# Score tile of the attention phases split into two PSUM tiles, with two maxima and two exponentials per row block

## The chip, the cores and the metric

One Trainium2 chip, 8 cores. Every core runs the same program on its own sequence of 2048 tokens. The metric is the device time in microseconds of the slowest core.

## The reference, cut to what matters

```python
x = L0_attn_hidden_states            # (8, 2048, 2048), one batch row for each core
xn = _layernorm(x)
x = x + _L0_attn_ref(xn) * _silu(_L0_ffn_ref(xn))
xn = _layernorm(x)
x = x + _L1_attn_ref(xn) * _silu(_L1_ffn_ref(xn))

def _L0_attn_ref(...):               # 16 heads of 128, causal
    scores = einsum('bhqd,bhkd->bhqk', q, k) * scale
    scores = where(causal, scores, finfo.min)
    attn = einsum('bhqk,bhkd->bhqd', softmax(scores), v)
    return attn @ w_o.T
def _L1_attn_ref(...):               # 16 query heads, one key and one value head, no mask
    attn = einsum('bhqk,bkd->bhqd', softmax(q @ k.T * SCALE), v)
    return attn @ o_w.T
```

The change lies in the two softmax attentions. The feed-forward parts are untouched.

## The kernel before, in words

The program is a sequence of phases, each closed by a barrier: layer norm, q/k/v projections, attention, output projection and feed-forward of layer 0, then the same of layer 1. Within a phase each engine gets its own list of instructions, written out by a Python function, and marks on semaphores tie the lists together. Each engine works its list strictly in the order written.

All VectorE, ScalarE and GpSimd instructions go through the class `_Fence` (from line 69). Before each instruction it puts a wait on that engine's own semaphore, up to the count of all instructions so far, so an instruction starts only when its predecessor on the same engine has finished. This is why line 86 stands beside nearly all VectorE (DVE) and ScalarE (ACT) instructions in the profile. `k.bump(..., mark=...)` names the count that an instruction reaches, `k.wt(engine, mark)` waits for it.

`phase_att(L)` (from line 566) handles 16 heads one after the other, and per head 16 blocks `qt` of 128 query rows. `nchf(qt)` says how many chunks of 512 keys a block needs: always 4 in layer 1, and 1, 1, 1, 1, 2, 2, ... 4 in the causal layer 0. For one block the work is:

- TensorE (PE): one 128x512 matmul for each chunk into the PSUM tile `SC` (2048 fp32 columns, line 621), after the exponential of the block before has read `SC`;
- VectorE: in layer 0 adds the mask to the last chunk, then takes the negated row maximum `negm` over all chunks (TENSOR_REDUCE), then waits for the exponential, takes the reciprocal `rz` of the row sum and scales the probabilities in `PSB` (TENSOR_SCALAR);
- ScalarE: the exponential of `SC + negm` into `PSB`, with the row sum in `zz` (ACTIVATE and ACTIVATION_READ_ACCUMULATOR), after the transposes of the block before have read `PSB`;
- TensorE: 128x128 transposes of `PSB` into the two halves of `PP` (line 592, function `transp`), which ScalarE copies into `PT` (function `ptevac`).

After four blocks `_att_pv` (line 696) multiplies the transposed probabilities with the values into `OT` (line 703): 16 matmuls in layer 1, and 4, 8, 12, 16 in layer 0. VectorE copies `OT` out (CAST). On TensorE the scores of block `qt` stand ahead of the transposes of block `qt - 1`, and `_att_pv` of a group of four stands behind both. On VectorE the scaling of a block stands ahead of the maximum of the next block, and the CAST of a group stands between them where `qt` is 4, 8 or 12. On ScalarE the copies of block `qt - 1` stand behind the exponential of block `qt`.

SyncE only loads the next heads' q and v in these phases, and GpSimd has nothing to do.

Of the kernel before, what the change touches and what calls it, by code (L numbers as in the profile page):

```python
# [9 lines left out]
F32 = mybir.dt.float32  # L10
BF16 = mybir.dt.bfloat16
I32 = mybir.dt.int32
AF = mybir.ActivationFunctionType
AX = mybir.AxisListType.X
# [3 lines left out]
NT = 16  # L18
# [75 lines left out]
class KB:  # L94
# [471 lines left out]
    def phase_att(self, L):  # L566
        k = self
        causal = (L == 0)
        QH = [k.Cp[:, 0:2048], k.Cp[:, 2048:4096]]
        VH = [k.Cp[:, 4096:6144], k.Cp[:, 6144:8192]]  # L570
        PSB = k.Cp[:, 8192:10240]
        PT = k.Cp[:, 10240:18432]
        negm = k.st1[:, 0:1]; zz = k.st1[:, 1:2]; rz = k.st1[:, 2:3]

        with self.nc.psum_tensor(f"SC{L}", [128, 2048], F32) as SC, \
             self.nc.psum_tensor(f"PP{L}", [128, 2048], BF16) as PP, \
             self.nc.psum_tensor(f"OT{L}", [128, 512], F32) as OT:
            pph = [PP[:, 0:1024], PP[:, 1024:2048]]

            def nchf(qt):  # L580
                return qt // 4 + 1 if causal else 4

            def transp(t, h, qt, ppq):
                nkb = nchf(qt) * 4
                k.wt(t, f"a{L}pn_{h}_{qt}")
                for b in range((nkb + 7) // 8):
                    half = b % 2
                    if half in ppq:
                        k.wt(t, ppq[half])
                    j0, j1 = b * 8, min(nkb, b * 8 + 8)  # L590
                    for j in range(j0, j1):
                        ins = t.transpose(pph[half][:, (j - j0) * 128:(j - j0 + 1) * 128],  # L592
                                          PSB[:, j * 128:(j + 1) * 128], k.ident[:])
                    k.bump(ins, "sT", mark=f"a{L}tpb_{h}_{qt}_{b}")
                    ppq[half] = f"a{L}pte_{h}_{qt}_{b}"
                k.marks[f"a{L}tp_{h}_{qt}"] = k.marks[f"a{L}tpb_{h}_{qt}_{(nkb-1)//8}"]

            def syncf(sy):
                for h in range(HEADS):
                    if h >= 2:  # L600
                        k.wt(sy, f"a{L}hdone_{h-2}")
                    sy.dma_start(out=QH[h % 2][:], in_=k.q_hb[h]).then_inc(k.sem(f"dq{h%2}"), 16)
                    c0 = h * 128 if L == 0 else 0
                    sy.dma_start(out=VH[h % 2][:].rearrange("p (n t) -> p n t", n=16),
                                 in_=k.v_hb.rearrange("n p t -> p n t")[:, :, c0:c0 + 128]
                                 ).then_inc(k.sem(f"dq{h%2}"), 16)
                    k.bump(None, f"dq{h%2}", 32, mark=f"a{L}qv_{h}")

            def tenf(t):
                ppq = {}  # L610
                for h in range(HEADS):
                    k.wt(t, f"a{L}qv_{h}")
                    for qt in range(NT):
                        nch = nchf(qt)
                        if qt > 0:
                            k.wt(t, f"a{L}exp_{h}_{qt-1}")
                        elif h > 0:
                            k.wt(t, f"a{L}exp_{h-1}_{NT-1}")
                        for c in range(nch):
                            kbase = h * 2048 if L == 0 else 0  # L620
                            ins = t.matmul(SC[:, c * 512:(c + 1) * 512],  # L621
                                           QH[h % 2][:, qt * 128:(qt + 1) * 128],
                                           k.Bp[:, kbase + c * 512: kbase + c * 512 + 512],
                                           start=True, stop=True)
                        k.bump(ins, "sT", mark=f"a{L}sc_{h}_{qt}")
                        if qt > 0:
                            transp(t, h, qt - 1, ppq)
                            if (qt - 1) % 4 == 3:
                                self._att_pv(t, L, h, (qt - 1) // 4, causal, VH, PT, OT)
                    transp(t, h, NT - 1, ppq)  # L630
                    self._att_pv(t, L, h, 3, causal, VH, PT, OT)

            def vecf(v):
                for h in range(HEADS):
                    for qt in range(NT):
                        nch = nchf(qt)
                        k.wt(v, f"a{L}sc_{h}_{qt}")
                        if causal:
                            off = qt % 4
                            v.tensor_tensor(SC[:, (nch - 1) * 512:nch * 512],  # L640
                                            SC[:, (nch - 1) * 512:nch * 512],
                                            k.msk()[:, off * 512:(off + 1) * 512], OP.add)
                        ins = v.tensor_reduce(negm, SC[:, 0:nch * 512], AX, OP.max, negate=True)
                        k.bump(ins, "sV", mark=f"a{L}negm_{h}_{qt}")
                        k.wt(v, f"a{L}exp_{h}_{qt}")
                        ins = v.reciprocal(rz, zz)
                        k.bump(ins, "sV", mark=f"a{L}rz_{h}_{qt}")
                        k.wt(v, f"a{L}rz_{h}_{qt}")
                        ins = v.tensor_scalar_mul(PSB[:, 0:nch * 512], PSB[:, 0:nch * 512], rz)
                        k.bump(ins, "sV", mark=f"a{L}pn_{h}_{qt}")  # L650
                        if qt % 4 == 0 and qt >= 4:
                            g = qt // 4 - 1
                            k.wt(v, f"a{L}pv_{h}_{g}")
                            ins = v.tensor_copy(k.A[:, h * 2048 + g * 512: h * 2048 + g * 512 + 512], OT[:])
                            k.bump(ins, "sV", mark=f"a{L}oev_{h}_{g}")
                    k.wt(v, f"a{L}pv_{h}_3")
                    ins = v.tensor_copy(k.A[:, h * 2048 + 3 * 512: h * 2048 + 3 * 512 + 512], OT[:])
                    k.bump(ins, "sV", mark=f"a{L}oev_{h}_3")
                    k.marks[f"a{L}hdone_{h}"] = k.marks[f"a{L}oev_{h}_3"]

            def ptevac(sc, h, qt):
                nkb = nchf(qt) * 4
                if qt % 4 == 0:
                    if qt > 0:
                        k.wt(sc, f"a{L}pv_{h}_{qt//4 - 1}")
                    elif h > 0:
                        k.wt(sc, f"a{L}pv_{h-1}_3")
                for b in range((nkb + 7) // 8):
                    k.wt(sc, f"a{L}tpb_{h}_{qt}_{b}")
                    j0, j1 = b * 8, min(nkb, b * 8 + 8)  # L670
                    dst = PT.rearrange("p (n t) -> p n t", n=16)[:, j0:j1,
                                                                 (qt % 4) * 128:(qt % 4) * 128 + 128]
                    src = pph[b % 2][:, 0:(j1 - j0) * 128].rearrange("p (n t) -> p n t", n=j1 - j0)
                    ins = sc.copy(dst, src)
                    k.bump(ins, "sS", mark=f"a{L}pte_{h}_{qt}_{b}")
                k.marks[f"a{L}ptall_{h}_{qt}"] = k.marks[f"a{L}pte_{h}_{qt}_{(nkb-1)//8}"]

            def scaf(sc):
                for h in range(HEADS):
                    for qt in range(NT):  # L680
                        nch = nchf(qt)
                        k.wt(sc, f"a{L}negm_{h}_{qt}")
                        if qt > 0:
                            k.wt(sc, f"a{L}tp_{h}_{qt-1}")
                        elif h > 0:
                            k.wt(sc, f"a{L}tp_{h-1}_{NT-1}")
                        ins = sc.activation(PSB[:, 0:nch * 512], SC[:, 0:nch * 512], AF.Exp,
                                            bias=negm, scale=1.0, accum_out=zz)
                        k.bump(ins, "sS", mark=f"a{L}exp_{h}_{qt}")
                        if qt > 0:  # L690
                            ptevac(sc, h, qt - 1)
                    ptevac(sc, h, NT - 1)

            self.phase(f"att{L}", {"tensor": tenf, "vector": vecf, "scalar": scaf, "sync": syncf})

    def _att_pv(self, t, L, h, g, causal, VH, PT, OT):
# [598 lines left out]
```

How the kernel before makes its waits and increments, by code:

```python
    def then_inc(self, *a, **kw):  # L52
        return self
# [27 lines left out]
        def f(*args, **kw):  # L81
            kb = self._kb
            sn = self._sname
            kb.sem(sn)
            self._eng.wait_ge(kb.sem_h[sn], kb.cnt.get(sn, 0))
            ins = real(*args, **kw)
            kb.cnt[sn] = kb.cnt.get(sn, 0) + 1
            if not isinstance(ins, _MockIns):
                ins.then_inc(kb.sem_h[sn], 1)
            return ins
# [20 lines left out]
    def bump(self, ins, n, amt=1, mark=None):  # L111
        if n in AUTOMAP:
            sn = AUTOMAP[n]
            self.sem(sn)
            v = self.cnt.get(sn, 0)
            if mark is not None:
                self.marks[mark] = (sn, v)
            return v
        self.sem(n)
        self.cnt[n] += amt
        if mark is not None:
            self.marks[mark] = (n, self.cnt[n])
        if ins is not None and not isinstance(ins, _MockIns):
            ins.then_inc(self.sem_h[n], amt)
        return self.cnt[n]
# [1 line left out]
    def wt(self, eng, mark):  # L127
        got = self.marks.get(mark)
        if got is None:
            if self.mock:
                return
            raise KeyError(f"unresolved mark {mark}")
        n, v = got
        eng.wait_ge(self.sem(n), v)
# [1 line left out]
    def wtv(self, eng, n, v):  # L136
        eng.wait_ge(self.sem(n), v)
# [166 lines left out]
            def syncf(sy):  # L304
# [14 lines left out]
                    if L == 1:  # L319
                        k.wt(sy, f"ln{L}x1_{i}")
                        sy.dma_start(out=k.x1_h[i], in_=XF[i % 2][:]).then_inc(k.sem("st"), 16)
                        k.bump(None, "st", 16)
```

## Time and profile before

| | |
|---|---|
| median of the two timed runs | 12048.83 us (12025.86 and 12071.81) |
| the profiled execution | 11688.41 us |
| its span, slowest core (core 3) | 11686.7 us |
| spans of the eight cores | 11662.9 to 11686.7 us |
| busy PE, DVE, ACT, share of the span | 62%, 32%, 23% |
| attention of layer 0, about | 1269 to 3028 us of the span |
| attention of layer 1, about | 6732 to 8939 us of the span |

All times below are of the profiled execution on core 3. PE is the matmul part of TensorE and PEld its weight loads. In a timeline the first column is the start and the second the duration in us, and a bracket at the end tells the idle time of the engine ahead of the row and what ended it. PEclk is the clock granted to TensorE as a share of full speed. In lists of waits the two numbers behind the colon are the total in us and the number of times.

### The profile page before, as it was taken

To read this page: it belongs to the slowest core of one execution; us is meant where nothing else is said; L and a number is where in the kernel's file an instruction comes from. 1 tells how busy PE (TensorE), PEld (TensorE's weight loads), DVE (VectorE), ACT (ScalarE), POOL (GpSimd) and SP (SyncE) were. 2 spreads that over 40 slices of the span, in tenths; PEclk is the share of its full clock that TensorE was granted. 3 is DMA by queue.
4 is the path that set the end of the run, shared out by engine and by line. 5 is a ranking of instruction groups with operands and counts; after the bars stand their busy time and mean duration, and the time that the engine had idled before them with its cause. 6 is when DMAs were issued, how large, how long until landed. Compare 5 with 4: busy or idle time off the path is not lost. (4 is left out here: it accounts for less than half of the span.)

```text
span 11686.7 us, 101792 instructions; the slowest of 8 cores (11662.9 to 11686.7 us)
## 1 busy us (share of the span) xinstructions
PE 7210.2 (62%) x35408; PEld 3457.3 (30%) x35408; DVE 3725.4 (32%) x5016; ACT 2678.8 (23%) x3690; POOL 134.9 (1%) x233
## 2 busy tenths in 40 slices
PE   1299544444679997192640845555555799997790
PEld 0144222222234443141320322222222344443340
DVE  4421344444224445707212233333332111110002
ACT  2200243334101112202112044444442000000000
POOL 0000000000000000000000000000000000000000
PEclk9999766566789998595875967777777899998995
DMA  1133100000242321141333300000001222223444
GB/s 49 47 65 54 29 11 11 8 11 8 45 92 54 63 53 43 32 82 42 61 96 125 75 13 11 8 8 8 8 8 36 76 49 54 49 54 86 105 81 174
DMA packets 426151, 580.66 MB, mean 50 GB/s; under 512 B 257200, under 2 KB 347312, under 8 KB 401456
## 3 DMA queue, kind: packets, MB, share of 16 engines
q0 software_dynamic: 75216, 237.39, 12.0%
q1 hardware_dynamic: 350432, 336.77, 9.1%
q8 instruction: 291, 4.77, 0.2%
q14 instruction: 212, 1.74, 0.1%
HBM read 655.71 MB, written 155.71 MB: 69 GB/s over the span
## 5 line engine op out<-in xcount | busy, mean ns | idle before, releaser
L621 PE MATMUL SC<-P 128*128 128x512 bf16 x1664 | 683.4, 544 | 1307.2 <-ACT P L86 1279.4
L86 ACT ACTIVATE P<-SC,st 128x2048 bf16<-128x2048 f32 (+3 forms) x512 | 843.4, 1647 | 2107.3 <-DVE st L86 2107.2
L86 DVE TENSOR_TENSOR P<-P 128x512 f32<-128x512 f32 (+6 forms) x700 | 691.6, 988 | 1683.0 <-DMA P<-g_hb 1611.2
L86 DVE TENSOR_REDUCE st<-SC 128x1 f32<-128x2048 f32 (+3 forms) x512 | 968.4, 1891 | 210.9 <-PE SC L621 174.4
L703 PE MATMUL OT<-P 128*128 128x512 bf16 x1664 | 610.9, 544 | 565.9 <-ACT P L86 484.7
L488 PE MATMUL QP<-P 128*128 128x512 bf16 x4224 | 919.4, 380 | 24.3 <-DMA P<-wqk 13.0
L86 ACT COPY P<-PP 128x1024 bf16<-128x1024 bf16 (+1 forms) x896 | 852.3, 951 | 93.1 <-PE PP L592 15.6
L592 PE MATMUL PP<-identS,P 128*128 128x128 bf16 x6656 | 717.9, 288 | 196.5 <-DVE P L86 187.2
L592 PEld LDWEIGHTS PP<-identS,P 128*128 128x128 bf16 x6656 | 634.8, 133 | 471.9 <-issue 448.3
L1082 PE MATMUL F1G<-P 128*128 128x512 bf16 x2816 | 624.5, 383 | 175.9 <-DVE P L86 117.1
L1172 PE MATMUL F1D<-P 128*128 128x512 bf16 x2816 | 617.5, 381 | 112.8 <-SPq L1137 112.8
L816 PE MATMUL F0P<-P 128*128 128x512 bf16 x2816 | 638.0, 380 | 68.5 <-DMA P<-w 68.5
L820 PE MATMUL F0P<-P 128*128 128x512 bf16 x2816 | 636.5, 379 | 0.0
L621 PEld LDWEIGHTS SC<-P 128*128 128x128 bf16 x1664 | 168.6, 115 | 1580.5 <-issue 1528.4
L995 PE MATMUL F0D<-P 128*128 128x512 bf16 x2816 | 617.0, 381 | 3.7 <-ACT P L86 3.7
L1088 PE MATMUL F1U<-P 128*128 128x512 bf16 x2816 | 615.0, 379 | 0.0
L488 PEld LDWEIGHTS QP<-P 128*128 128x128 bf16 x4224 | 413.6, 98 | 523.0 <-issue 31.4
L437 PE MATMUL TP<-identS,P 128*128 128x128 bf16 x512 | 59.7, 309 | 753.1 <-ACT P L86 753.1
L730 PE MATMUL WOP<-P 128*128 128x512 bf16 x2048 | 447.4, 382 | 106.1 <-POOLq L719 106.1
L86 DVE TENSOR_SCALAR P<-F1U,us_s 128x2048 f32<-128x2048 f32 x44 | 103.4, 2350 | 1201.8 <-PE F1U L1088 1201.8
L703 PEld LDWEIGHTS OT<-P 128*128 128x128 bf16 x1664 | 205.4, 129 | 929.7 <-issue 890.8
L982 PE MATMUL F0T<-identS,P 128*128 128x128 bf16 x704 | 103.0, 300 | 609.9 <-DVE P L86 609.9
(78 smaller groups left out, 5276.9 us busy)
## 6 DMA issues: line engine op xcount, KB each, us to landing
P<-w POOLq DMA_DIRECT2D x22, 2048.0 KB, 27.5
P<-w2p POOLq DMA_DIRECT2D x32, 1408.0 KB, 10.7
P<-wgu POOLq DMA_DIRECT2D x44, 1024.0 KB, 9.6
P<-wd POOLq DMA_DIRECT2D x32, 1408.0 KB, 10.6
P<-x SPq DMA_DIRECT2D x32, 1024.0 KB, 5.0
gn_hb<-P SPq DMA_DIRECT2D x176, 128.0 KB, 1.7
P<-gn_hb SPq DMA_DIRECT2D x176, 128.0 KB, 2.1
hf_h<-P SPq DMA_DIRECT2D x44, 512.0 KB, 6.2
```

Source lines behind the costliest of these rows:

```text
L86: ins = real(*args, **kw)
L488: ins = t.matmul(pq, WS[n % 2][:, ht * 128:(ht + 1) * 128], k.A[:, ht * 2048 + tc * 512: ht * 2048 + tc * 512 + 512], start=(ht == 0), sto ...
L592: ins = t.transpose(pph[half][:, (j - j0) * 128:(j - j0 + 1) * 128], PSB[:, j * 128:(j + 1) * 128], k.ident[:])
L621: ins = t.matmul(SC[:, c * 512:(c + 1) * 512], QH[h % 2][:, qt * 128:(qt + 1) * 128], k.Bp[:, kbase + c * 512: kbase + c * 512 + 512], sta ...
L703: ins = t.matmul(OT[:], VH[h % 2][:, kt * 128:(kt + 1) * 128], PT[:, kt * 512:(kt + 1) * 512], start=(kt == 0), stop=(kt == ktn - 1))
L730: ins = t.matmul(pq, k.A[:, hd * 2048 + ts * 128: hd * 2048 + ts * 128 + 128], k.Bp[:, hd * 2048 + ec * 512: hd * 2048 + ec * 512 + 512], ...
L816: t.matmul(X1[pp], k.Bp[:, ht * 2048 + tt * 128: ht * 2048 + tt * 128 + 128], W1S[fc % 2][:, ht * 512:(ht + 1) * 512], start=(ht == 0), st ...
L820: ins = t.matmul(X3[pp], k.Bp[:, ht * 2048 + tt * 128: ht * 2048 + tt * 128 + 128], W3S[fc % 2][:, ht * 512:(ht + 1) * 512], start=(ht == ...
L995: ins = t.matmul(DN[:, half * 1024 + tc * 512: half * 1024 + tc * 512 + 512], W2L[nn % 2][:, ft * 128:(ft + 1) * 128], iq2[ft][:, tc * 512 ...
L1082: t.matmul(GP[:, tc * 512:(tc + 1) * 512], WG[ft % 4][:, ht * 128:(ht + 1) * 128], k.Bp[:, ht * 2048 + tc * 512: ht * 2048 + tc * 512 + 51 ...
L1088: ins = t.matmul(UP[:, tc * 512:(tc + 1) * 512], WU[ft % 4][:, ht * 128:(ht + 1) * 128], k.Bp[:, ht * 2048 + tc * 512: ht * 2048 + tc * 51 ...
L1172: ins = t.matmul(DN[:, half * 1024 + tc * 512: half * 1024 + tc * 512 + 512], WD[nn % 2][:, ft * 128:(ft + 1) * 128], hfm[ft][:, tc * 512: ...
```

## The change

`SC` becomes two PSUM tiles `SCA` and `SCB` of 1024 columns each. The first `ha = (n + 1) // 2` of the `n` chunks go to `SCA`, the other `hb = n - ha` to `SCB`. With one chunk there is no second half. TensorE waits for the exponential of `SCA` ahead of the next block's first half, and for that of `SCB` ahead of the second half. VectorE takes a maximum of each half and joins them with a minimum of the negated values, or copies the one value where there is one half. ScalarE takes an exponential of each half with the joint maximum and a row sum of each, and VectorE adds the two sums, or copies the one, ahead of the reciprocal. Nothing else in the lists is moved.

```diff
-        negm = k.st1[:, 0:1]; zz = k.st1[:, 1:2]; rz = k.st1[:, 2:3]
-
-        with self.nc.psum_tensor(f"SC{L}", [128, 2048], F32) as SC, \
+        negma = k.st1[:, 0:1]; negmb = k.st1[:, 1:2]; negm = k.st1[:, 2:3]
+        za = k.st1[:, 3:4]; zb = k.st1[:, 4:5]; zs = k.st1[:, 5:6]; rz = k.st1[:, 6:7]
...
+        def haf(qt):
+            n = nchf(qt)
+            return (n + 1) // 2, n - (n + 1) // 2
+
+        with self.nc.psum_tensor(f"SCA{L}", [128, 1024], F32) as SCA, \
+             self.nc.psum_tensor(f"SCB{L}", [128, 1024], F32) as SCB, \
...
             def tenf(t):
...
-                        if qt > 0:
-                            k.wt(t, f"a{L}exp_{h}_{qt-1}")
-                        elif h > 0:
-                            k.wt(t, f"a{L}exp_{h-1}_{NT-1}")
-                        for c in range(nch):
-                            kbase = h * 2048 if L == 0 else 0
-                            ins = t.matmul(SC[:, c * 512:(c + 1) * 512],
+                        ha, hb = haf(qt)
+                        kbase = h * 2048 if L == 0 else 0
+                        if lastA is not None:
+                            k.wt(t, lastA)
+                        for c in range(ha):
+                            ins = t.matmul(SCA[:, c * 512:(c + 1) * 512],
                                            QH[h % 2][:, qt * 128:(qt + 1) * 128],
                                            k.Bp[:, kbase + c * 512: kbase + c * 512 + 512],
                                            start=True, stop=True)
-                        k.bump(ins, "sT", mark=f"a{L}sc_{h}_{qt}")
+                        k.bump(ins, "sT", mark=f"a{L}scA_{h}_{qt}")
+                        lastA = f"a{L}expA_{h}_{qt}"
+                        if hb:
+                            if lastB is not None:
+                                k.wt(t, lastB)
+                            for c in range(ha, ha + hb):
+                                ins = t.matmul(SCB[:, (c - ha) * 512:(c - ha + 1) * 512],
...
+                            k.bump(ins, "sT", mark=f"a{L}scB_{h}_{qt}")
+                            lastB = f"a{L}expB_{h}_{qt}"
...
-                        ins = v.tensor_reduce(negm, SC[:, 0:nch * 512], AX, OP.max, negate=True)
-                        k.bump(ins, "sV", mark=f"a{L}negm_{h}_{qt}")
-                        k.wt(v, f"a{L}exp_{h}_{qt}")
-                        ins = v.reciprocal(rz, zz)
+                        ins = v.tensor_reduce(negma, SCA[:, 0:ha * 512], AX, OP.max, negate=True)
+                        k.bump(ins, "sV", mark=f"a{L}negA_{h}_{qt}")
+                        if hb:
+                            k.wt(v, f"a{L}scB_{h}_{qt}")
...
+                            ins = v.tensor_reduce(negmb, SCB[:, 0:hb * 512], AX, OP.max, negate=True)
+                            k.bump(ins, "sV", mark=f"a{L}negB_{h}_{qt}")
+                            k.wt(v, f"a{L}negB_{h}_{qt}")
+                            ins = v.tensor_tensor(negm, negma, negmb, OP.min)
+                        else:
+                            k.wt(v, f"a{L}negA_{h}_{qt}")
+                            ins = v.tensor_copy(negm, negma)
+                        k.bump(ins, "sV", mark=f"a{L}neg_{h}_{qt}")
+                        if hb:
+                            k.wt(v, f"a{L}expB_{h}_{qt}")
+                            ins = v.tensor_tensor(zs, za, zb, OP.add)
+                        else:
+                            k.wt(v, f"a{L}expA_{h}_{qt}")
+                            ins = v.tensor_copy(zs, za)
+                        k.bump(ins, "sV")
+                        k.wtv(v, "sVa", k.cnt["sVa"])
+                        ins = v.reciprocal(rz, zs)
...
-                        k.wt(sc, f"a{L}negm_{h}_{qt}")
+                        ha, hb = haf(qt)
+                        k.wt(sc, f"a{L}neg_{h}_{qt}")
...
-                        ins = sc.activation(PSB[:, 0:nch * 512], SC[:, 0:nch * 512], AF.Exp,
-                                            bias=negm, scale=1.0, accum_out=zz)
-                        k.bump(ins, "sS", mark=f"a{L}exp_{h}_{qt}")
+                        ins = sc.activation(PSB[:, 0:ha * 512], SCA[:, 0:ha * 512], AF.Exp,
+                                            bias=negm, scale=1.0, accum_out=za)
+                        k.bump(ins, "sS", mark=f"a{L}expA_{h}_{qt}")
+                        if hb:
+                            ins = sc.activation(PSB[:, ha * 512:(ha + hb) * 512],
+                                                SCB[:, 0:hb * 512], AF.Exp,
+                                                bias=negm, scale=1.0, accum_out=zb)
+                            k.bump(ins, "sS", mark=f"a{L}expB_{h}_{qt}")
```

In the rows of the order below, `sT`, `sVa` and `sSa` are the semaphores of TensorE, VectorE and ScalarE, and P16 and st1 are the tiles that hold `PSB`, `PT` and the row statistics. First VectorE in layer 1, from the maximum of one block to that of the next, before:

```order
L86 TENSOR_REDUCE st1<-SC1 128x1 [waits sT,sVa]
L86 RECIPROCAL st1<-st1 128x1 [waits sSa,sVa]
L86 TENSOR_SCALAR P16<-P16,st1 128x2048 [waits sVa]
L86 TENSOR_REDUCE st1<-SC1 128x1 [waits sT,sVa]
L86 RECIPROCAL st1<-st1 128x1 [waits sSa,sVa]
```

And the same stretch after:

```order
L86 TENSOR_REDUCE st1<-SCA1 128x1 [waits sT,sVa]
L86 TENSOR_REDUCE st1<-SCB1 128x1 [waits sT,sVa]
L86 TENSOR_TENSOR st1<-st1 128x1 [waits sVa]
L86 TENSOR_TENSOR st1<-st1 128x1 [waits sSa,sVa]
L86 RECIPROCAL st1<-st1 128x1 [waits sVa]
L86 TENSOR_SCALAR P16<-P16,st1 128x2048 [waits sVa]
L86 TENSOR_REDUCE st1<-SCA1 128x1 [waits sT,sVa]
```

Three instructions have become six: a second maximum, the minimum of the two, and the sum of the two row sums, which now is the one that waits for ScalarE. The next block's first maximum still stands behind the scaling.

ScalarE in layer 1, one block and the start of the next, before:

```order
L86 ACTIVATE P16,st1<-SC1,st1 128x2048 [waits sVa,sT,sSa]
L86 COPY P16<-PP1 128x8x128 [waits sT,sSa] x2
L86 ACTIVATE P16,st1<-SC1,st1 128x2048 [waits sVa,sT,sSa]
L86 COPY P16<-PP1 128x8x128 [waits sT,sSa] x2
L86 ACTIVATE P16,st1<-SC1,st1 128x2048 [waits sVa,sT,sSa]
```

And after:

```order
L86 ACTIVATE P16,st1<-SCA1,st1 128x1024 [waits sVa,sT,sSa]
L86 ACTIVATE P16,st1<-SCB1,st1 128x1024 [waits sSa]
L86 COPY P16<-PP1 128x8x128 [waits sT,sSa] x2
L86 ACTIVATE P16,st1<-SCA1,st1 128x1024 [waits sVa,sT,sSa]
L86 ACTIVATE P16,st1<-SCB1,st1 128x1024 [waits sSa]
```

Each exponential has become two, both ahead of the copies. TensorE in layer 1, from the last transposes of one block over the next scores, after (before, the four score matmuls stood together behind one wait for ScalarE):

```order
L627 MATMUL SCA1<-P16 128x512 [waits sSa]
L627 MATMUL SCA1<-P16 128x512
L637 MATMUL SCB1<-P16 128x512 [waits sSa]
L637 MATMUL SCB1<-P16 128x512
L598 MATMUL PP1<-identS,P16 128x128 [waits sVa,sSa]
```

The second pair has a wait of its own, and the transposes stay behind both pairs.

## Rows read from the trace of the kernel before

**Rows 1.** Busy time by stretch, the attention phases of layers 0 and 1

```profile
core 3: us, PE busy (x) PEld busy (x) DVE busy (x) ACT busy (x) POOL busy (x), PEclk, DMA share, GB/s
1269.00:3017.00 1748.00, 763.58 (x3808) 379.48 (x3808) 787.14 (x1085) 694.21 (x892) 0.00 (x0) 0.61 0.04 9
6725.00:8935.00 2210.00, 1148.22 (x6135) 624.93 (x6136) 864.97 (x831) 1046.46 (x1025) 0.00 (x0) 0.70 0.03 8
```

**Rows 2.** Waits, 6740 to 8930 us (attention of layer 1)

```profile
ACT P L86 <- DVE st L86: 1096.8, 255, 10.5
...
DVE st L86 <- PE SC L621: 157.3, 199, 1.3
PE PP L592 <- DVE P L86: 72.9, 26, 5.0
```

**Rows 3.** Waits, 1270 to 3017 us (attention of layer 0)

```profile
DVE SC L86 <- PE SC L621: 106.3, 138, 15.9
```

**Rows 4.** Timeline of one block in the attention of layer 1

```profile
7508.58 1.97 ACT L86 ACTIVATE P<-SC,st 128x2048 bf16<-128x2048 f32 x1 [2.48 <-DVE st L86]
7510.44 0.19 ACT L86 ACTIVATION_READ_ACCUMULATOR P<-SC,st 128x1 f32 x1
7510.72 2.11 ACT L86 COPY P<-PP 128x1024 bf16<-128x1024 bf16 x2
...
7510.78 1.87 PE L621 MATMUL SC<-P 128*128 128x512 bf16 x4 [3.26 <-ACT P L86]
7510.80 0.16 DVE L86 RECIPROCAL st<-st 128x1 f32<-128x1 f32 x1 [2.43 <-ACT P L86]
7511.14 0.76 DVE L86 TENSOR_SCALAR P<-P,st 128x2048 bf16<-128x2048 bf16 x1 [0.18 <-DVE st L86]
...
7512.44 1.86 PE L592 MATMUL PP<-identS,P 128*128 128x128 bf16 x16
...
7512.82 2.29 DVE L86 TENSOR_REDUCE st<-SC 128x1 f32<-128x2048 f32 x1 [0.92 <-PE SC L621]
7515.31 1.97 ACT L86 ACTIVATE P<-SC,st 128x2048 bf16<-128x2048 f32 x1 [2.48 <-DVE st L86]
```

**Rows 5.** Groups by shape in 1269 to 3017 us: maxima of four widths

```profile
L86 DVE TENSOR_REDUCE st<-SC 128x1 f32<-128x2048 f32 x64 | 146.7, 2292 | 7.0 <-DVE SC L86 0.5
...
L86 DVE TENSOR_REDUCE st<-SC 128x1 f32<-128x1536 f32 x64 | 112.5, 1758 | 7.0 <-DVE SC L86 0.5
...
L86 DVE TENSOR_REDUCE st<-SC 128x1 f32<-128x1024 f32 x64 | 78.4, 1224 | 7.0 <-DVE SC L86 0.5
...
L86 DVE TENSOR_REDUCE st<-SC 128x1 f32<-128x512 f32 x64 | 44.3, 692 | 6.6
```

**Rows 6.** Timeline, layer 0: exponentials of 512 and of 1024 columns

```profile
1277.05 0.69 ACT L86 ACTIVATE P<-SC,st 128x512 bf16<-128x512 f32 x1 [2.67 <-DVE st L86]
1277.64 0.19 ACT L86 ACTIVATION_READ_ACCUMULATOR P<-SC,st 128x1 f32 x1
...
2184.76 1.11 ACT L86 ACTIVATE P<-SC,st 128x1024 bf16<-128x1024 f32 x1 [2.46 <-DVE st L86]
2185.77 0.19 ACT L86 ACTIVATION_READ_ACCUMULATOR P<-SC,st 128x1 f32 x1
```

**Rows 7.** Timeline of the first layer norm: small operations in a chain on VectorE

```profile
23.82 0.15 DVE L86 TENSOR_SCALAR st<-st 128x1 f32<-128x1 f32 x1 [0.17 <-DVE st L86]
24.08 0.16 DVE L86 RECIPROCAL st<-st 128x1 f32<-128x1 f32 x1
24.42 0.15 DVE L86 TENSOR_SCALAR st<-st 128x1 f32<-128x1 f32 x1 [0.17 <-DVE st L86]
```

**Rows 8.** Timeline, layer 0: a reciprocal that starts late behind its exponential

```profile
1281.08 0.19 ACT L86 ACTIVATION_READ_ACCUMULATOR P<-SC,st 128x1 f32 x1
...
1281.80 0.16 DVE L86 RECIPROCAL st<-st 128x1 f32<-128x1 f32 x1 [1.50 <-ACT P L86]
```

**Rows 9.** Matmuls into OT by stretch, the two attention phases

```profile
core 3: us, PE busy (x) PEld busy (x) DVE busy (x), PEclk, DMA share, GB/s
1269.00:3017.00 1748.00, 235.38 (x624) 75.85 (x624) 43.57 (x63) 0.61 0.04 9
6725.00:8935.00 2210.00, 367.05 (x1015) 126.67 (x1016) 43.56 (x63) 0.70 0.03 8
```

More of the change, by code:

```diff
@@ L572, in phase_att, with nchf @@
         PT = k.Cp[:, 10240:18432]
-        negm = k.st1[:, 0:1]; zz = k.st1[:, 1:2]; rz = k.st1[:, 2:3]
-        with self.nc.psum_tensor(f"SC{L}", [128, 2048], F32) as SC, \
+        negma = k.st1[:, 0:1]; negmb = k.st1[:, 1:2]; negm = k.st1[:, 2:3]
+        za = k.st1[:, 3:4]; zb = k.st1[:, 4:5]; zs = k.st1[:, 5:6]; rz = k.st1[:, 6:7]
+        def nchf(qt):
+            return qt // 4 + 1 if causal else 4
+        def haf(qt):
[3 more added lines that the diff above has]
+             self.nc.psum_tensor(f"SCB{L}", [128, 1024], F32) as SCB, \
              self.nc.psum_tensor(f"PP{L}", [128, 2048], BF16) as PP, \
@@ L578, in phase_att @@
             pph = [PP[:, 0:1024], PP[:, 1024:2048]]
-            def nchf(qt):
-                return qt // 4 + 1 if causal else 4
             def transp(t, h, qt, ppq):
@@ L610, in tenf @@
                 ppq = {}
+                lastA = None
+                lastB = None
                 for h in range(HEADS):
@@ L613, in tenf @@
                     for qt in range(NT):
-                        nch = nchf(qt)
-                        if qt > 0:
-                            k.wt(t, f"a{L}exp_{h}_{qt-1}")
-                        elif h > 0:
-                            k.wt(t, f"a{L}exp_{h-1}_{NT-1}")
-                        for c in range(nch):
-                            kbase = h * 2048 if L == 0 else 0
-                            ins = t.matmul(SC[:, c * 512:(c + 1) * 512],
+                        ha, hb = haf(qt)
[4 more added lines that the diff above has]
+                            ins = t.matmul(SCA[:, c * 512:(c + 1) * 512],
                                            QH[h % 2][:, qt * 128:(qt + 1) * 128],
@@ L624, in tenf @@
                                            start=True, stop=True)
-                        k.bump(ins, "sT", mark=f"a{L}sc_{h}_{qt}")
+                        k.bump(ins, "sT", mark=f"a{L}scA_{h}_{qt}")
[5 more added lines that the diff above has]
+                                ins = t.matmul(SCB[:, (c - ha) * 512:(c - ha + 1) * 512],
+                                               QH[h % 2][:, qt * 128:(qt + 1) * 128],
+                                               k.Bp[:, kbase + c * 512: kbase + c * 512 + 512],
+                                               start=True, stop=True)
+                            k.bump(ins, "sT", mark=f"a{L}scB_{h}_{qt}")
+                            lastB = f"a{L}expB_{h}_{qt}"
                         if qt > 0:
@@ L636, in vecf @@
                         nch = nchf(qt)
[L637 to L641, printed above, removed]
-                                            k.msk()[:, off * 512:(off + 1) * 512], OP.add)
-                        ins = v.tensor_reduce(negm, SC[:, 0:nch * 512], AX, OP.max, negate=True)
@@ L644, in vecf @@
-                        k.bump(ins, "sV", mark=f"a{L}negm_{h}_{qt}")
-                        k.wt(v, f"a{L}exp_{h}_{qt}")
-                        ins = v.reciprocal(rz, zz)
+                        ha, hb = haf(qt)
+                        off = qt % 4
+                        k.wt(v, f"a{L}scA_{h}_{qt}")
+                        if causal and hb == 0:
+                            v.tensor_tensor(SCA[:, (ha - 1) * 512:ha * 512],
+                                            SCA[:, (ha - 1) * 512:ha * 512],
+                                            k.msk()[:, off * 512:(off + 1) * 512], OP.add)
@@ new lines, in vecf @@
+                        ins = v.tensor_reduce(negma, SCA[:, 0:ha * 512], AX, OP.max, negate=True)
+                        k.bump(ins, "sV", mark=f"a{L}negA_{h}_{qt}")
+                        if hb:
+                            k.wt(v, f"a{L}scB_{h}_{qt}")
+                            if causal:
+                                v.tensor_tensor(SCB[:, (hb - 1) * 512:hb * 512],
+                                                SCB[:, (hb - 1) * 512:hb * 512],
+                                                k.msk()[:, off * 512:(off + 1) * 512], OP.add)
+                            ins = v.tensor_reduce(negmb, SCB[:, 0:hb * 512], AX, OP.max, negate=True)
[5 more added lines that the diff above has]
+                            ins = v.tensor_copy(negm, negma)
@@ L680, in scaf @@
                     for qt in range(NT):
-                        nch = nchf(qt)
-                        k.wt(sc, f"a{L}negm_{h}_{qt}")
+                        ha, hb = haf(qt)
+                        k.wt(sc, f"a{L}neg_{h}_{qt}")
                         if qt > 0:
```

## The prediction, made before the changed kernel ran

> **What bounds the kernel now.** I read the busy time by stretch first. The change touches only the two attention phases, 1748 and 2210 us of the span, and no engine is full there: in the first PE is busy 764 us, DVE 787, ACT 694, in the second 1148, 865 and 1046 [rows 1]. So something serial sets the time. The list of waits says which: in layer 1 ScalarE waits 1096.8 us for VectorE's statistics, 255 times, which is every exponential but one [rows 2]. The timeline of one block then shows the ring [rows 4]: exponential at 7508.58, its row sum read by 7510.63 (7510.44 + 0.19), scores on PE from 7510.78, maximum on VectorE from 7512.82 for 2.29, next exponential at 7515.31. That is 6.73 us for a block: 2.05 exponential, 2.19 until the maximum starts, 2.29 maximum, 0.20 to the exponential. The reciprocal and the scaling (7510.80 to 7511.90) lie beside the scores: VectorE then stands idle 0.92 for the scores. The transposes (7512.44, 1.86 long) lie beside the maximum. So the score matmuls are on the ring, and the change takes them off it. The questions are what is late next, and what the halves cost.
>
> **What is late next.** After the change the first scores start behind the first exponential and are done early, the second pair starts behind the second exponential and, at 0.43 us a matmul (the four took 1.87), is ready about 1.2 us after it. But VectorE works in order, and the next block's first maximum stands behind the sum, the reciprocal and the scaling, which wait for the second exponential. So the early scores wait for VectorE. The new ring is second exponential end, sum, reciprocal, scaling, maximum, maximum, minimum, exponential, exponential: VectorE and ScalarE in turn, nothing beside them. Queued behind VectorE's new wait for the exponential are the scaling (TensorE's transposes wait for it) and the next maxima (ScalarE waits for them).
>
> **The terms, each price from a row.**
>
> (a) Minimum, or copy where there is one half, between the last maximum and the exponential: 512 blocks. A small VectorE operation after an explicit wait for its predecessor costs 0.34 us: start at 24.08, the next one at 24.42, of which 0.16 are the operation and 0.18 the wait [rows 7]; reciprocal to scaling in the ring is the same 0.34 [rows 4]. 512 x 0.34 = +174.
>
> (b) Exponential in two. 2048 columns take 2.05 to the end of the row sum [rows 4], 1024 take 1.20, 512 take 0.78 [rows 6]. The next ACT instruction starts 0.09 later (7510.63 to 7510.72). Two halves of 1024 are 1.20 + 0.09 + 1.20 = 2.49, and two of 512 are 1.65 against 1.20: 0.45 more each time. Layer 1 has 256 such blocks, layer 0 has 192 (its 64 blocks with one chunk stay whole). 448 x 0.45 = +202.
>
> (c) Maximum in two. 2 x 1.224 + 0.10 between them - 2.292 = 0.26; 1.224 + 0.692 + 0.10 - 1.758 = 0.26; 2 x 0.692 + 0.10 - 1.224 = 0.26 [rows 5]; the 0.10 is the gap of a VectorE operation without an explicit wait (24.08 - 23.82 - 0.15) [rows 7]. 448 x 0.26 = +116.
>
> (d) The wait for scores goes. VectorE idled for them 157.3 us in layer 1 (199 times) and 106.3 in layer 0 (138 times), the latter with one wait of 15.9 at the phase's start that stays [rows 2, 3]. Of each of these about 0.10 is the gap that any operation has. So -(157.3 - 19.9) - (90.4 - 13.7) = -137 - 77 = -214.
>
> (e) The sum of the row sums is on the path now, ahead of the reciprocal, at the price of (a), in the 12 blocks per head and phase behind which no OT matmuls stand: 384 x 0.34 = +131. In the three blocks at qt 4, 8 and 12 it is hidden: VectorE there waits for OT anyway, which starts behind ScalarE's copies. At (f) the head's last block the transposes wait for the scaling (TensorE waited 72.9 us in 26 long waits for that [rows 2]), so it shows again: 32 x 0.34 = +11.
>
> TensorE issues the same matmuls. It starts its second pair behind a wait of its own, and the transposes queued behind that pair are released at the scaling's end, about 1.6 us after the exponential, later than the pair is done. They then have the two maxima, 2.5 us, as cover against 1.86 of work. If that cover fell, TensorE would be back in the ring, but there is 0.7 to spare and the minimum behind it. No DMA issue and no SyncE or GpSimd instruction moves.
>
> Sum: 174 + 202 + 116 - 214 + 131 + 11 = +420 us. For one plain block of layer 1: 6.73 becomes 2.49 + 1.70 (0.17 + 0.34 + 0.34 + 0.75 + 0.10) + 2.55 + 0.34 + 0.20 = 7.28, although the wait for the scores is gone.
>
> On the profiled execution 11688.4 + 420 = 12108, or 3.6% more. The median of the timed runs, 12048.8, lies 3.1% above the profiled execution, and nothing in the trace says why. All the terms but (d) are of VectorE and ScalarE, so I carry the 420 over as it is: 12469. If the runs of the changed kernel come in like the profiled execution, they would read 12108, so the range has to reach down to there.
>
> **Bounds.** A small operation costs at least 0.26, if it were as one without an explicit wait [rows 7], and at most about 0.69, if each started as late as the reciprocal at 1281.80, 0.53 behind the sum's end where the plain case is 0.17 [rows 8]. For 512 + 416 of them that is -74 to +325. I take 0.34: rows 4 and 7 both show it for this very sequence. The OT matmuls run at a mixed clock: 0.61 and 0.70 of full on the mean over the phases, their busy time 235 and 367 us [rows 9]. 1664 of them at 0.427 are 710 us, at 0.213 they are 354; they are now at about 602, so a changed clock could move the time by about -250 to +108. I take 0, since the pause ahead of each group stays.
>
> **Rivals.**
>
> 1. TensorE's clock rises. The score matmuls spread over the block and the pauses on TensorE get shorter, the OT groups run at full clock throughout (2.4 GHz), and -250 is gained: +170, or 1.5%, no measurable change. It decides once three quarters of that gain come. For it: the granted clock does reach full level within these groups now. Against it: the block gets longer with the same matmuls, and the pause ahead of OT, during ScalarE's copies, is untouched. The granted clock of 0.61 and 0.70 [rows 1] shows it at the half level, 1.2 GHz, for more than half of these phases. The Trainium skill ("TensorE: Matmul & The Clock Gate", "HAM oscillation — how this bites in real kernels") says that bursts with pauses between them keep falling back to half clock, which goes with the rows.
>
> 2. The change does what its two tiles suggest: VectorE takes the first maximum during the second exponential. That would hide 1.22 + 0.10 in 336 blocks with two halves (192 in layer 1, 144 in layer 0), 443 us: 420 - 443 = -23, no change, on the other side of my forecast. It needs the maximum ahead of the wait for the exponential in VectorE's list, and there it stands behind it. The Trainium skill ("Perfetto Trace Analysis", "Optimizing Scalar/DVE Operations") speaks for this rival: where these engines aren't saturated but cause bubbles elsewhere, breaking instructions up may let work finish sooner. By the rows it only helps if the piece can start sooner.
>
> 3. The halves cost only their durations, without gaps: 960 x 0.16 + 448 x (0.156 + 0.35) - 214 = +166, or 1.4%, no measurable change. For it: busy time alone, if one reads only the durations of the groups. Against it: the fence puts a full wait between any two, and rows 4 and 7 show the gaps. The Trainium skill ("Perfetto Trace Analysis", "Optimizing Scalar/DVE Operations") gives about 60 ns of overhead per instruction for VectorE in SBUF, 125 in PSUM, and 51 for ScalarE in PSUM; an estimate from these is 448 x 0.176 + 960 x 0.06 - 214 = -77. The trace does not agree: its rows show two to nine times that where every instruction waits for the one before.
>
> 4. Many of the new waits end late, as in rows 8. If all did: 420 + 325 = +745, or 6.4%. Such late starts are rare now, so a few us are likelier.
>
> **How the numbers follow.** My forecast 0.91, rival 1 0.03, rival 2 0.02, rival 3 0.01, rival 4 0.03. A measurement of this kernel tells about 2% from no change, 234 us here. Forecast and rival 4 are slower: 0.94. Rivals 1, 2 and 3 lie within 2%, 0.05 with what scatter adds, and 0.01 is left for faster. Within the forecast the lower price of small operations still gives +346, or 3.0%. The range: from the sum on the profiled execution less a little, 12080, to the sum on the median plus 60 for late waits and OT groups at the lower clock, 12530. With a base that is known it would be no wider than 12395 to 12530.
>
> **What would show it.** Blocks of layer 1 in 7.28 us instead of 6.73; VectorE's wait for scores (157.3) down to nearly its gaps; the first TENSOR_REDUCE right behind the TENSOR_SCALAR by 0.10; exponentials of 1024 columns 1.29 apart; the minimum 0.18 behind the second maximum; the attention phases longer by about 200 us each (layer 0 217, layer 1 202) and all others the same. It is wrong if a first maximum starts before the second exponential ends, if small operations take other than 0.34, or if the OT groups change their mean length.

## The result and the profile after

| | before | after |
|---|---|---|
| timed runs, median | 12008.57 us (10 runs) | 12275.32 us (11 runs) |
| profiled execution | 11688.41 us | 12127.77 us |
| its span, slowest core | 11686.7 us | 12126.2 us |
| attention of layer 0 | 1754.1 us | 1977.8 us |
| attention of layer 1 | 2200.4 us | 2399.5 us |
| all the rest of the span | 7732.2 us | 7748.9 us |

The changed kernel is slower: the ratio is 1.0357, with a 95% interval from 1.023 to 1.0483. That ratio is of the fast executions alone, while the table's medians are of all executions, with those in which one die or both ran slower, and lie 2.2% apart (267 us). The lower end of the interval is not far above the 2% that can be told from no change, so the size of the effect is read from the attention phases.

The attention rows count from the start of a phase's first exponential to the end of its last OT matmul, on the core with the longest span. The phases outside attention, which no kernel here changes, vary by some hundreds of us between executions, and TensorE's granted clock varies with them: in the profiled execution of the kernel before they took 7723 us (median of the eight cores) at 0.88 of full clock, in one of the experiments below 8169 us at 0.82 to 0.84. The attention phases agree from core to core: within 3 us before, and within 11 us in layer 0 and 2 us in layer 1 after. So the experiments are compared by the attention phases, each on one profiled execution.

The busy time by stretch, of the changed kernel, answers to [rows 1]:

```profile
core 7: us, PE busy (x) PEld busy (x) DVE busy (x) ACT busy (x) POOL busy (x), PEclk, DMA share, GB/s
1269.00:3251.00 1982.00, 824.18 (x3840) 379.63 (x3840) 899.68 (x1791) 765.62 (x1281) 0.00 (x0) 0.58 0.04 8
6941.00:9348.00 2407.00, 1233.92 (x6144) 590.97 (x6144) 987.48 (x1600) 1136.11 (x1537) 0.00 (x0) 0.59 0.03 7
```

[rows 1] stop some us short of the phases' ends. With their windows drawn out to 3029 and 8941 us VectorE is busy 788.75 and 865.66 us before, ScalarE 698.58 and 1046.46. So VectorE executes some 700 and 770 instructions more than before and is busy 111 and 122 us longer; ScalarE is busy 67 and 90 us longer. That is 178 and 211 us more of work, nearly all on the ring, and 77 and 137 us of waiting for scores went. The phases grew by 224 and 199 us, so about 123 and 125 us more lie in no busy time: they are gaps between instructions. The granted clock fell from 0.70 to 0.59 in layer 1.

The timeline of one plain block of layer 1, after, answers to [rows 4]:

```profile
7706.87 1.11 ACT L86 ACTIVATE P<-SCA,st 128x1024 bf16<-128x1024 f32 x1 [4.79 <-DVE st L86]
7707.88 0.19 ACT L86 ACTIVATION_READ_ACCUMULATOR P<-SCA,st 128x1 f32 x1
7708.17 1.11 ACT L86 ACTIVATE P<-SCB,st 128x1024 bf16<-128x1024 f32 x1
...
7708.22 1.01 PE L627 MATMUL SCA<-P 128*128 128x512 bf16 x2 [2.34 <-ACT P L86]
7709.18 0.19 ACT L86 ACTIVATION_READ_ACCUMULATOR P<-SCB,st 128x1 f32 x1
...
7709.51 1.01 PE L637 MATMUL SCB<-P 128*128 128x512 bf16 x2 [0.29 <-ACT P L86]
7709.54 0.16 DVE L86 TENSOR_TENSOR st<-st 128x1 f32<-128x1 f32 x1 [2.88 <-ACT P L86]
7709.87 0.16 DVE L86 RECIPROCAL st<-st 128x1 f32<-128x1 f32 x1 [0.17 <-DVE st L86]
7710.21 0.75 DVE L86 TENSOR_SCALAR P<-P,st 128x2048 bf16<-128x2048 bf16 x1 [0.17 <-DVE st L86]
7711.07 1.22 DVE L86 TENSOR_REDUCE st<-SCA 128x1 f32<-128x1024 f32 x1
...
7712.40 1.23 DVE L86 TENSOR_REDUCE st<-SCB 128x1 f32<-128x1024 f32 x1
7714.15 0.16 DVE L86 TENSOR_TENSOR st<-st 128x1 f32<-128x1 f32 x1 [0.53 <-DVE st L86]
```

The exponentials start 1.30 apart. The sum of row sums starts 0.17 behind the second one's end (7709.37), the reciprocal 0.33 later, the scaling 0.34 later, and the first maximum 0.11 behind the scaling's end, with no wait for scores: those of the first half were done at 7709.23, those of the second at 7710.52. The last line's minimum starts late (0.53), as 8 of the 256 do in layer 1; the plain case is 0.17. The ring before this one, from 7699.58 to 7706.87, took 7.29 us against 6.73 before.

The waits in layer 1 after the change (6956 to 9345 us), against [rows 2]:

```profile
ACT P L86 <- DVE st L86: 1177.8, 255, 10.9
DVE st L86 <- ACT P L86: 739.2, 255, 3.2
...
PE PP L598 <- DVE P L86: 213.6, 199, 5.9
DVE st L86 <- DVE st L86: 91.5, 509, 0.5
```

VectorE's wait for score matmuls, 157.3 us before, has no row of its own any more. In its place stand 91.5 us in which VectorE waits for itself, ahead of minimum and reciprocal, 509 times 0.18, which is a wait that the fence and the marks make. ScalarE waits for VectorE longer than before. TensorE's transposes, which used to find their input ready, now wait for the scaling in 199 of 255 blocks (26 before): only half of the score matmuls is left behind the second exponential (done at 7710.52 above), and the scaling, with the sum ahead of it, ends at 7710.96.

The matmuls into OT, against [rows 9]:

```profile
core 7: us, PE busy (x) PEld busy (x) DVE busy (x), PEclk, DMA share, GB/s
1269.00:3251.00 1982.00, 249.75 (x640) 79.36 (x640) 43.59 (x63) 0.58 0.04 8
6941.00:9348.00 2407.00, 368.29 (x1024) 128.26 (x1024) 43.91 (x64) 0.59 0.03 7
```

They are 10 us longer in layer 0 (240 before, with the 16 matmuls that [rows 9] cut off) and much the same in layer 1 (370.5 before, with the 9 of 1024 that [rows 9] lack).

### The profile page after: what moved, and what is told of

Same layout as the page of the kernel before. It is cut to its first block and busy times, and to the rows that moved or that the text cites. A ratio compares the mean times of both kernels' runs of the same rounds, so it can differ in the third digit from the quotient of the medians.

```text
span 12126.2 us, 107998 instructions; the slowest of 8 cores (12067.6 to 12126.2 us)
## 1 busy us (share of the span) xinstructions
PE 7348.1 (61%) x35408; PEld 3419.7 (28%) x35408; DVE 3959.7 (33%) x6488; ACT 2834.7 (23%) x4586; POOL 135.0 (1%) x233
## 5 line engine op out<-in xcount | busy, mean ns | idle before, releaser
L627 PE MATMUL SCA<-P 128*128 128x512 bf16 x896 | 410.8, 541 | 1174.7 <-ACT P L86 1146.4
L86 ACT ACTIVATE P<-SCA,st 128x1024 bf16<-128x1024 f32 (+1 forms) x512 | 515.4, 1007 | 2318.4 <-DVE st L86 2318.4
L86 DVE TENSOR_TENSOR st<-st 128x1 f32<-128x1 f32 x928 | 148.1, 160 | 1331.5 <-ACT P L86 1213.7
L86 DVE TENSOR_REDUCE st<-SCA 128x1 f32<-128x1024 f32 (+1 forms) x512 | 558.8, 1091 | 70.5 <-PE SCA L627 16.4
L86 DVE TENSOR_REDUCE st<-SCB 128x1 f32<-128x1024 f32 (+1 forms) x448 | 480.6, 1073 | 49.0 <-DVE SCB L86 3.7
```

Of the source, the lines that this page charges most:

```text
L86: ins = real(*args, **kw)
L627: ins = t.matmul(SCA[:, c * 512:(c + 1) * 512], QH[h % 2][:, qt * 128:(qt + 1) * 128], k.Bp[:, kbase + c * 512: kbase + c * 512 + 512], st ...
```

## The experiments

For each kernel the attention phases of layer 0 and layer 1 are given (medians of the eight cores) with their sum; the kernel before has 1753.9 + 2200.4 = 3954, the changed kernel 1980.2 + 2399.2 = 4379.

**The early scores undone.** All scores of a block wait for the last exponential of the block before.

```diff
-                        if lastA is not None:
-                            k.wt(t, lastA)
+                        if last is not None:
+                            k.wt(t, last)
...
-                            if lastB is not None:
-                                k.wt(t, lastB)
```

> The changed kernel with one part undone: all scores of a block wait for the last exponential of the block before, so no score matmul starts early. My theory (the next block's first maximum waits for sum, reciprocal and scaling, 1.70 us behind the exponential, while the first two scores are done 1.33 us behind it and the other two by 2.2, before the second maximum at 3.03): nothing changes, span within 15 us of the changed kernel's 12126. Rival (the early start is what removed the 214 us of waits): up to +214, about 12340.

Measured: 1977.2 + 2399.6 = 4377, 3 us less than the changed kernel; span 12107.5. My theory held. The timeline of a plain block of layer 1:

```profile
7722.99 0.19 ACT L86 ACTIVATION_READ_ACCUMULATOR P<-SCB,st 128x1 f32 x1
...
7723.33 1.01 PE L626 MATMUL SCA<-P 128*128 128x512 bf16 x2 [3.72 <-ACT P L86]
...
7724.02 0.75 DVE L86 TENSOR_SCALAR P<-P,st 128x2048 bf16<-128x2048 bf16 x1 [0.18 <-DVE st L86]
7724.13 1.06 PE L634 MATMUL SCB<-P 128*128 128x512 bf16 x2
...
7724.88 1.23 DVE L86 TENSOR_REDUCE st<-SCA 128x1 f32<-128x1024 f32 x1
```

The scores of the first half start only behind the second exponential, and are still done (7724.34) before the scaling ends (7724.77). The second half is done at 7725.19, ahead of its own maximum. So the two exponentials, whose purpose is to let scores start early, buy nothing here.

**One maximum over a joint tile.** One tile `SC`, one TENSOR_REDUCE and no minimum; two exponentials, early scores and the sum stay. (Where the number of chunks in the first half grows, in layer 0, the first scores wait for both exponentials.)

```diff
-                        ins = v.tensor_reduce(negma, SCA[:, 0:ha * 512], AX, OP.max, negate=True)
...
-                            ins = v.tensor_tensor(negm, negma, negmb, OP.min)
+                        ins = v.tensor_reduce(negm, SC[:, 0:nch * 512], AX, OP.max, negate=True)
```

> The changed kernel with one score tile and one maximum over it; the two exponentials, the early first scores and the sum of the row sums stay. Terms (a) minimum 512 x 0.34 = 174 and (c) second maximum 448 x 0.26 = 116 go: 12126 - 290 = 11836, or +150 over the kernel before. A rival that the halves cost only durations (0.16 and 0.156) gives -152: 11974.

Measured: 1858.0 + 2237.3 = 4095, 284 us less than the changed kernel, where (a) + (c) gave 290. About 11 of the 284 are OT groups that ran shorter in layer 1 (353 us against 365). Its span, 12101.3, is not the 11836 that I expected: the phases outside attention took 7974 us in this execution (median of the cores), 248 more than in the changed kernel's, at a granted clock of 0.85 against 0.88. The attention phases decide here, and they say that the gaps belong to the price.

**The next block's first maximum ahead of the wait for the exponential.** Rival 2 made real, in VectorE's list, except where OT matmuls stand between.

```diff
                         k.bump(ins, "sV", mark=f"a{L}neg_{h}_{qt}")
+                        if early(qt):
+                            maxa(h, qt + 1)
                         if hb:
                             k.wt(v, f"a{L}expB_{h}_{qt}")
```

> The changed kernel with the first maximum of the next block put ahead of VectorE's wait for the second exponential, where no OT group stands between (rival 2 of the prediction made real). Rival 2 as it was priced: -443 us, 11683. Now, from the trace after: the first scores start 0.15 behind the first exponential and take 1.01, so they are ready just when the second exponential ends; the maximum then holds up the scaling and with it the transposes, which end late. Theory: no gain, 0 to +100 us, about 12190.

Measured: 1988.3 + 2445.9 = 4434, 55 us more than the changed kernel. The waits of layer 1 in it (7080 to 9520 us):

```profile
ACT P L86 <- DVE st L86: 638.6, 63, 10.8
...
ACT P L86 <- PE PP L598: 597.2, 208, 5.2
DVE st L86 <- PE SCA L627: 575.1, 192, 4.0
```

VectorE now waits for the first scores 192 times, and in 208 blocks ScalarE is released not by the statistics but by the transposes, which stand behind the delayed scaling. The plain block became 7.56 us. So even with the order that the two tiles suggest there was no overlap to win: in the timeline of the changed kernel the first pair of scores ends at 7709.23 and the second exponential, with its row sum, at 7709.37. That holds at the half level of TensorE's clock, where the pair takes 1.01 us; no run shows this order with plain blocks at the full level.

**One more small operation.** A copy of the joint maximum between minimum and exponential, 512 times.

```diff
+                        k.bump(ins, "sV")
+                        k.wtv(v, "sVa", k.cnt["sVa"])
+                        ins = v.tensor_copy(negn, negm)
...
-                                            bias=negm, scale=1.0, accum_out=za)
+                                            bias=negn, scale=1.0, accum_out=za)
```

> The changed kernel with one more VectorE operation on one column (a copy of the joint maximum) between the minimum and the exponential, 512 times. If such an operation costs 0.34 us on the ring: +174, about 12300. If it costs only its duration of 0.16: +82, about 12208.

Measured: 2070.7 + 2459.2 = 4530, 151 us more than the changed kernel, nearer to 174 than to 82. In plain blocks of layer 1 the mean is 7.67 us against 7.34, 0.33 each, much as priced. The rest of the way to 174 was given back by the OT groups, which took 341 us in layer 1 instead of 365 (means over the cores), since more of their matmuls followed each other by 0.22 us instead of 0.43.

**Only the maximum split, in the kernel before.** One exponential and no early scores; a maximum of each half and the minimum.

```diff
+                        if nch > 1:
+                            v.tensor_reduce(negma, SC[:, 0:ha * 512], AX, OP.max, negate=True)
+                            k.wt(v, f"a{L}scB_{h}_{qt}")
...
+                            ins = v.tensor_tensor(negm, negma, negmb, OP.min)
```

> The kernel before with only the maximum split: VectorE takes a maximum of the first half as soon as those scores are there, then of the second, then the minimum. One exponential, one row sum, no early scores. Terms: (a) and (c) cost 0.34 + 0.26 in 448 blocks = +269; VectorE's wait for scores shrinks from 2.19 to 1.36 behind the exponential in plain blocks of layer 1 (mean of 192: -0.72, -138) and by 13 x 0.3 us or so per head in layer 0 (-74). Sum +57: 11744. If the waits only go because scores start early, they stay here and the sum is +269: 11956.

Measured: 1802.8 + 2234.4 = 4037, 83 us more than before and 342 less than the changed kernel. (The whole took 11997.92 us and not 11744, since the phases outside attention took 7890 us, 167 more than before.) So most of the change's cost is that of the second exponential and the sum, and the wait for scores goes without them:

```profile
7606.05 1.97 ACT L86 ACTIVATE P<-SC,st 128x2048 bf16<-128x2048 f32 x1 [4.45 <-DVE st L86]
...
7608.25 1.87 PE L622 MATMUL SC<-P 128*128 128x512 bf16 x4 [3.29 <-ACT P L86]
...
7608.62 0.76 DVE L86 TENSOR_SCALAR P<-P,st 128x2048 bf16<-128x2048 bf16 x1 [0.18 <-DVE st L86]
7609.48 2.55 DVE L86 TENSOR_REDUCE st<-SC 128x1 f32<-128x1024 f32 x2
```

The first maximum starts 0.10 behind the scaling while two of the four score matmuls still run. A typical plain block of layer 1 takes 6.51 us, 0.22 less than before; on the mean of all plain blocks it is 6.54 against 6.65, since some blocks before were shorter than 6.73. What is lost again is lost where VectorE hardly waited for scores: the split's 0.60 a block behind OT groups. The 26 us above my sum are mostly the OT groups of layer 1, 387 us instead of 368 (means over the cores), in which more matmuls followed each other by 0.43 us instead of 0.22.

**The OT matmuls one block later, in the kernel before.** The blocks with an OT group took twice a plain one (13.8 against 6.7 us in layer 1), since the next scores stood behind the group on TensorE, as the timeline of the kernel before shows:

```profile
7487.92 1.97 ACT L86 ACTIVATE P<-SC,st 128x2048 bf16<-128x2048 f32 x1 [2.48 <-DVE st L86]
...
7492.43 5.88 PE L703 MATMUL OT<-P 128*128 128x512 bf16 x16 [5.49 <-ACT P L86]
...
7498.14 1.03 PE L621 MATMUL SC<-P 128*128 128x512 bf16 x4
...
7499.34 2.29 DVE L86 TENSOR_REDUCE st<-SC 128x1 f32<-128x2048 f32 x1 [0.17 <-DVE P L86]
...
7501.84 1.97 ACT L86 ACTIVATE P<-SC,st 128x2048 bf16<-128x2048 f32 x1 [9.66 <-DVE st L86]
```

```diff
-                        if qt > 0:
-                            transp(t, h, qt - 1, ppq)
-                            if (qt - 1) % 4 == 3:
-                                self._att_pv(t, L, h, (qt - 1) // 4, causal, VH, PT, OT)
+                        n = h * NT + qt
+                        if n > 0:
+                            m = n - 1
+                            transp(t, m // NT, m % NT, ppq)
+                            if m % 4 == 0 and m >= 4:
+                                g = m // 4 - 1
+                                self._att_pv(t, L, g // 4, g % 4, causal, VH, PT, OT)
...
-                        if qt % 4 == 0 and qt >= 4:
+                        if n % 4 == 1 and n >= 5:
```

> The kernel before with only the place of the OT matmuls moved: a group's matmuls stand one block later on TensorE, behind the next block's scores and transposes, also across heads, and its copy on VectorE one block later. In a block with OT matmuls the ring is now 13.8 us in layer 1 (16.6 at a head's end) against 6.7 of a plain one. Expected: two blocks in 15.7 instead of 20.5 (23.3 at a head's end), so 48 x 4.8 + 15 x 7.7 = -345 in layer 1 and some -215 in layer 0: about 11130, ratio 0.95 (0.945 to 0.965). If the order of TensorE were not what those blocks wait for: no change.

Measured: 1509.3 + 1751.9 = 3261, 693 us less than before, where I expected some 560. The whole kernel did not show all of it on this chip: 11493.62 us at best against 11685.76 of the kernel before at best, and 11564.76 against 12045.9 in the median (4 and 7 runs), not the 11130 that I expected. In the profiled execution the phases outside attention took 8169 us, 446 more than before, at the lower clock told above. The edit does not touch them, and in the next kernel, which has the same edit, they took 7741 us; why they were long here is open. The timeline of such a block in layer 1:

```profile
7411.08 1.91 PE L592 MATMUL PP<-identS,P 128*128 128x128 bf16 x16
...
7411.46 2.29 DVE L86 TENSOR_REDUCE st<-SC 128x1 f32<-128x2048 f32 x1 [0.92 <-PE SC L621]
...
7412.78 5.14 PE L711 MATMUL OT<-P 128*128 128x512 bf16 x16
7413.95 1.97 ACT L86 ACTIVATE P<-SC,st 128x2048 bf16<-128x2048 f32 x1 [2.48 <-DVE st L86]
...
7417.75 1.23 PE L621 MATMUL SC<-P 128*128 128x512 bf16 x4
...
7418.10 0.69 DVE L86 CAST P<-OT 128x512 bf16<-128x512 f32 x1 [0.83 <-PE OT L711]
...
7419.15 2.29 DVE L86 TENSOR_REDUCE st<-SC 128x1 f32<-128x2048 f32 x1 [0.36 <-PE SC L621]
...
7419.29 0.68 PE L592 MATMUL PP<-identS,P 128*128 128x128 bf16 x8 [0.31 <-ACT P L86]
```

The group runs beside the maximum and the exponential, and the transposes behind it run beside the next maximum, which I had put behind it. The block with the group takes 7.19 us on the mean (this one 7.70).

**Both: OT later, and the maximum split in blocks with four chunks.**

```diff
+                        if nch == 4:
+                            k.wt(v, f"a{L}scA_{h}_{qt}")
+                            v.tensor_reduce(negma, SC[:, 0:1024], AX, OP.max, negate=True)
...
+                            ins = v.tensor_tensor(negm, negma, negmb, OP.min)
```

> The kernel with the OT matmuls one block later, and in addition the maximum in two halves in the blocks with four chunks only (the first half as soon as its two chunks of scores are there), one exponential. A plain block of layer 1 has then 6.51 us instead of 6.73 (as with the split maximum alone). 256 blocks of layer 1 and 64 of layer 0: 320 x 0.22 = -70 us in the attention phases, which take 3261 us without the split: about 3190. Against the kernel before: -760 us, ratio 0.93 to 0.96 with the scatter of the other phases. Rival: after an OT group the scores come late and in warm state, the split costs 0.6 there (80 blocks, +65 instead of -18): attention phases about 3260, no gain.

Measured: 1507.4 + 1750.9 = 3258, 3 us less than without the split. The rival came: plain blocks of layer 1 fell from 6.70 to 6.55 us on the mean, and those with an OT group rose from 7.19 to 7.65. There the maximum stands behind the copy of OT, and without the split it started only 0.23 behind that copy on the mean, so there was next to no wait for scores to save, and most of the split's 0.60 is on the ring. On its chip it took 11002.68 us at best, against 11686.76 of the kernel before at best, 5.9% less, and 11290.15 against 11836.99 in the median (6 and 7 runs). It beats both kernels, by the moved OT matmuls alone: the 684 us at best are close to the 696 by which its attention phases are shorter.

## Why the prediction was right

Right in direction, in the ring that it added up, and in size against the profiled executions; wrong in what it named as the reason that the wait for scores goes. By its own steps:

- The sum, +420 us, stands against +423 in the attention phases of the profiled executions (224 in layer 0 where 217 was written, 199 in layer 1 where 202 was; +425 in the medians of the eight cores), and 3.6% against the measured 3.57%. The parts fit less well than the sum, and that they cancel is luck: in layer 1 the plain blocks cost 132 us where the terms give 130, those at qt 4, 8 and 12 cost 59 where they give 50, and the heads' last ones 8 where they give 22.
- (a) and (e), 0.34 for a small operation behind an explicit wait: shown by the trace after (0.17 of wait, 0.16 of work; in layer 1 509 such waits with a mean of 0.18) and by the added copy (0.33 a plain block).
- (b), the second exponential at 0.45: the two stand 1.30 apart, 1.29 was in the working. It was not taken away alone, but the split maximum alone leaves 342 us of difference to the changed kernel, where (b) with the sum of the row sums and the copies of blocks with one half gives 202 + 142 + 22 = 366; 22 of the 24 us between the two are OT groups of layer 1, which took 387 us in that run and 365 in the changed kernel.
- (c) with (a): 290 predicted, 284 when taken away.
- (d), the wait for scores: it is gone. But the prediction put that down to the scores' early start. The runs show otherwise: with the early start undone nothing changes, and with the maximum split alone the wait goes too. What covers the scores is VectorE's own work ahead of the first maximum, together with a first maximum that needs only half of them.
- Rival 1: the granted clock fell instead of rising, and the OT groups changed by 10 us at most. Rival 2 was priced wrong: I had the early maximum hide 443 us and took the scores for ready, but they end with the second exponential, and the run gave +55 us. Rival 3, durations without gaps, fell with the joint maximum (284 against 152). Rival 4's late starts exist, 0.35 us each, in 21 of 768 minima, reciprocals and scalings of layer 1.
- The predicted time itself, 12469, lies above the measured 12275 though the difference was right. The step at fault is the base: I added to a median of two runs that lay 3.1% above the profiled execution, and carried that distance over, while the changed kernel's median lies 1.2% above its profiled execution. So the two medians differ by 267 us and not by 420. On the profiled execution the sum gave 12108 against 12127.8. The range was drawn wide enough for both bases, so that the measured median lies in it says little about the sum; the attention phases do.

## What to carry to other kernels

Splitting a tile so that the next producer can start early pays only if the consumer can take the piece earlier; look at what stands ahead of that consumer in its own engine's list, which here was 1.70 us of work, in which the first half of the scores (1.01 us) was done anyway. When every instruction waits for the one before it, price an added instruction by start to start, here 0.34 us where 0.16 is busy, and count how often it stands on the ring. And before splitting a stage by tenths of a us, look for the blocks that take twice the plain time: moving the OT matmuls by one block in TensorE's list took 693 of 3954 us from the attention phases.

## What the runs showed of the hardware

A VectorE instruction that follows another starts 0.10 to 0.11 us behind its end when only the fence's wait stands between, and 0.17 to 0.18 behind it in every place of these kernels where a second wait on the same semaphore stands ahead, as with minimum and reciprocal; no run takes that second wait away alone. Of the minima, reciprocals and scalings of layer 1 after the change, 21 of 768 come about 0.35 us later still (0.53 at 7714.15), and so do some starts behind ScalarE (the reciprocal of [rows 8]).

Off the ring TensorE's clock cost nothing in these kernels: in the changed kernel it was granted 0.59 instead of 0.70 of full speed over the attention of layer 1, the score matmuls of plain blocks ran at the half level, 1.2 GHz (two in 1.01 us, where two behind an OT group took 0.59), and the typical plain block took 7.29 us, where 7.28 had been added up from VectorE's and ScalarE's rows alone. With the early scores undone it was granted 0.63, and layer 1 took 2399.6 us against 2399.2. The OT groups are on the ring, and there the clock does count: 341 us in place of 365 with the added copy, and 387 in place of 368 with the maximum split alone.
